# Four graph layers on one core: a new order of work on each engine, and the last layer's maximum and product in one operation

### What does this kernel compute?

```python
# layer 0
weight = adj * jnp.exp(jnp.einsum('bqd,bkd->bqk', query, keyt))
weight = weight / jnp.sum(weight, axis=2, keepdims=True)
return jnp.einsum('bqk,bkd->bqd', weight, value)
# layer 1
return (adj @ x) @ w
# layer 2
agg = jnp.einsum('bij,bjf->bif', adj, x) / jnp.maximum(deg, EPS)
return jax.nn.relu(jnp.concatenate([x, agg], axis=2) @ W.T)
# layer 3
Xw = X @ Wv + bv
e = jax.nn.leaky_relu(sj[:, None, :] + si[:, :, None] + ab[0], negative_slope=0.2)
alpha_matrix = A * jnp.exp(e)
transition = alpha_matrix / (jnp.sum(alpha_matrix, axis=-1, keepdims=True) + 1e-12)
for k in range(3):
    H = H + Xk @ Wk[k] + bk[k]
    Xk = jnp.einsum('bij,bjd->bid', transition, Xk)
return jax.nn.relu(H)
# between the layers
h = jnp.maximum(_layernorm(x, axis=-1), 0.0)
x = x + layer(h, adj, ...)
```

### What does the change do?

The strings of the stages behind the first layer and of the start are written anew. The step `L` is gone: `exp3` computes exp(0.8 si + sj) from `si8`, and exp(0.2 sj) for each block once (`esj`), and `product3` takes the maximum of both and multiplies by the adjacency in one operation for each block. `mul3_done` counts blocks now, not pairs. `res3a` waits for the copy of its term, and `right3` makes one scaled column instead of two.

```diff
@@ -56,36 +56,34 @@
-BLOCKS_PE = "O4 T0 O5 T1 J0 O6 T2 J1 T3 J2 O7 T4 J3 T5 J4 F0 T6 J5 F1 T7 J6 F2 J7 F3 F4 F5 F6 F7"
-BLOCKS_ACT = "N0 H0 N1 N2 H1 R0 N3 H2 R1 N4 H3 R2 N5 H4 R3 N6 H5 R4 H6 R5 N7 H7 R6 R7"
-BLOCKS_DVE = ("X0 S0 X1 S1 X2 S2 H0 X3 S3 H1 X4 S4 R0 H2 R1 X5 S5 H3 X6 S6 R2 H4 R3 X7 S7 H5 R4 H6 R5 "
-              "H7 R6 R7 Q0")
-
-
-
-
-WEIGHTS_PE = ("O4 T0 O5 T1 J0 O6 T2 J1 I0 T3 J2 T4 I1 O7 J3 I2 T5 I3 G0 J4 G1 T6 J5 I4 T7 J6 G2 I5 J7 "
-              "G3 I6 G4 I7 G5 V0 G6 V1 V2 V3 G7 V4 V5 V6 V7")
-WEIGHTS_ACT = ("N0 H0 N1 N2 H1 R0 N3 H2 R1 N4 H3 R2 N5 H4 R3 N6 C0 N7 H5 G0 R4 H6 E0 H7 G1 R5 R6 E1 W0 "
-               "G2 R7 E2 C1 W1 G3 E3 G4 W2 E4 G5 W3 E5 W4 E6 G6 W5 E7 W6 G7 W7 K0 K1 K2 K3")
-WEIGHTS_DVE = ("X0 S0 X1 S1 X2 S2 H0 X3 S3 H1 X4 S4 R0 H2 R1 X5 S5 H3 X6 S6 R2 H4 X7 S7 R3 L0 H5 R4 H6 "
-               "L1 H7 P0 R5 R6 L2 P1 R7 W0 L3 P2 W1 L4 P3 W2 L5 P4 W3 L6 P5 W4 L7 D0 Y0 Y1 Y2 Y3 P6 W5 "
-               "P7 W6 W7")
-WEIGHTS_POOL = "N0 N1 N2 N3 N4 N5 N6 N7 S0 S1 S2 S3 S4 K4 K5 K6 K7 S5 S6 S7 B0 B1"
-
-TAIL_PE = "E0 E1 T4 E2 T5 E3 J4 T6 J5 T7 F4 J6 F5 J7 F6 F7"
-TAIL_ACT = "N4 N5 H4 N6 H5 N7 R4 H6 R5 H7 R6 R7"
-TAIL_DVE = "X4 S4 X5 X6 S5 X7 S6 S7 H4 H5 R4 H6 R5 H7 R6 R7"
-
-FIRST_PE = "M0 T0 T1 M1 T2 T3 b0 b1 t0 T4 T5 t1 J0 T6 T7 o0 J1 t2 t3 c0 c1"
-FIRST_ACT = "N0 N1 N2 H0 H1 N3 H2 H3 N4 N5 N6 H4 t0 H5 N7 H6 t1 H7 R0 t2 R1 t3"
-FIRST_DVE = "S0 S1 S2 S3 S4 S5 S6 S7 H0 H1 M0 M1 H2 H3 C0 H4 H5 t0 H6 t1 H7 B0 G0 t2 t3 V0"
-
-
-LAST_PE = "T0 T1 E0 E1 E2 T2 E3 T3 F4 T4 F5 T5 F6 T6 F7 T7 O4 t0 t1 O5 t2 O6 t3 O7"
-LAST_ACT = "N0 N1 N2 H0 H1 K4 K5 K6 K7 N3 H2 N4 H3 N5 H4 N6 H5 N7 H6 H7 t0 t1 t2 t3"
-LAST_DVE = ("S0 S1 S2 K0 K1 K2 K3 S3 S4 D4 Y4 D5 Y5 H0 Y6 Y7 H1 S5 H2 S6 H3 S7 H4 H5 H6 X0 H7 X1 X2 "
-            "X3 X4 t0 t1 X5 t2 X6 t3 X7")
+BLOCKS_PE = "O4 O5 T0 T1 O6 T2 J0 T3 J1 O7 J2 J3 T4 F0 T5 F1 F2 T6 T7 J4 J5 F3 J6 J7 F4 F5 F6 F7"
+BLOCKS_ACT = "N0 N1 H0 H1 N2 N3 N4 H2 H3 R0 R1 R2 N5 N6 R3 H4 H5 N7 R4 H6 H7 R5 R6 R7"
+BLOCKS_DVE = "X0 S0 X1 X2 S1 S2 X3 X4 X5 H0 S3 S4 X6 H1 H2 H3 R0 S5 R1 X7 Q0 S6 R2 R3 S7 H4 H5 H6 R4 H7 R5 R6 R7"
+
+
+
+
+WEIGHTS_PE = ("O4 T0 O5 T1 J0 T2 O6 T3 J1 J2 T4 I0 O7 J3 I1 J4 I2 T5 T6 I3 G0 G1 J5 T7 J6 G2 J7 I4 G3 G4 I5 I6 I7 "
+              "G5 G6 V0 V1 V2 V3 G7 V4 V5 V6 V7")
+WEIGHTS_ACT = ("N0 H0 N1 N2 N3 R0 H1 H2 H3 N4 R1 R2 N5 H4 N6 R3 R4 C0 H5 H6 N7 E0 R5 G0 H7 G1 R6 W0 R7 E1 G2 C1 E2 "
+               "W1 E3 W2 W3 E4 E5 W4 W5 G3 E6 E7 G4 G5 W6 W7 K0 K1 K2 G6 G7 K3")
+WEIGHTS_DVE = ("X0 S0 X1 X2 S1 S2 X3 H0 S3 X4 X5 S4 H1 H2 H3 S5 X6 S6 R0 H4 R1 X7 S7 R2 H5 R3 R4 H6 P0 H7 R5 W0 R6 "
+               "P1 R7 P2 W1 P3 W2 W3 P4 P5 W4 W5 D0 Y0 Y1 Y2 Y3 P6 P7 W6 W7")
+WEIGHTS_POOL = "N0 N1 N2 N3 N4 N5 N6 N7 B0 S0 S1 S2 S3 S4 S5 S6 K4 K5 K6 S7 K7 B1"
+
+TAIL_PE = "E0 E1 T4 E2 T5 J4 E3 T6 J5 T7 F4 J6 F5 J7 F6 F7"
+TAIL_ACT = "N4 H4 N5 N6 R4 H5 N7 H6 R5 R6 H7 R7"
+TAIL_DVE = "X4 S4 X5 S5 X6 X7 S6 S7 H4 R4 H5 R5 H6 H7 R6 R7"
+
+FIRST_PE = "T0 T1 M0 M1 T2 b0 b1 T3 o0 c0 T4 T5 t0 T6 T7 t1 J0 t2 t3 c1 J1"
+FIRST_ACT = "N0 N1 N2 H0 N3 N4 H1 H2 H3 N5 N6 N7 H4 H5 t0 H6 H7 t1 t2 t3 R0 R1"
+FIRST_DVE = "S0 S1 S2 S3 S4 S5 S6 S7 H0 M0 M1 C0 H1 B0 H2 G0 H3 H4 H5 H6 H7 t0 t1 t2 t3 V0"
+
+
+LAST_PE = "T0 T1 E0 E1 E2 T2 E3 T3 T4 F4 T5 F5 T6 F6 T7 F7 t0 t1 O4 O5 O6 t2 t3 O7"
+LAST_ACT = "N0 N1 H0 K4 K5 H1 N2 N3 N4 K6 K7 H2 H3 H4 N5 N6 N7 H5 H6 H7 t0 t1 t2 t3"
+LAST_DVE = ("S0 S1 S2 S3 K0 K1 S4 K2 K3 D4 Y4 D5 Y5 Y6 S5 Y7 S6 S7 H0 H1 H2 H3 H4 H5 H6 H7 X0 X1 X2 X3 X4 X5 t0 "
+            "t1 t2 X6 t3 X7")
 def gnn_program(nc, x_d, adjT_d, Wq_d, Wk_d, bq_d, bk_d, WvT_d, bv_d, w1_d, w2_d,
@@ -173,8 +171,8 @@
         g0 = sb("g0", [P, 1])
         s0 = sb("s0", [P, 1])
         g = sb("g", [P, NB])
-        sj8 = sb("sj8", [P, NB])
-        sj2 = sb("sj2", [P, NB])
+        sj = sb("sj", [P, NB])
+        esj = sb("esj", [P, NB])
         den = sb("den", [P, NB])
         esi = sb("esi", [P, NB])
         rden = sb("rden", [P, NB])
@@ -206,7 +204,7 @@
         res_done, res_read = sem("res_done"), sem("res_read")
         den_done, rden_done, x2_done, out_done = sem("den_done"), sem("rden_done"), sem("x2_done"), sem("out_done")
         si_done, si_read = sem("si_done"), sem("si_read")
-        leaky_done, e3_done = sem("leaky_done"), sem("e3_done")
+        esj_done, e3_done = sem("esj_done"), sem("e3_done")
         mul3_done, whi_done, wlo_done = sem("mul3_done"), sem("whi_done"), sem("wlo_done")
         r3_done, sj_done, esi_done = sem("r3_done"), sem("sj_done"), sem("esi_done")
         gh_done, g1_done, own_done = sem("gh_done"), sem("g1_done"), sem("own_done")
@@ -290,7 +288,7 @@
                     sp.wait_ge(mul_done, i * NT + 2 * (s - 1))
                     sp.wait_ge(alo_done, i * NV + s - 1)
                 else:
-                    sp.wait_ge(mul3_done, i * NV + s - 9)
+                    sp.wait_ge(mul3_done, i * NT + 2 * (s - 9))
             def graph(i, more):
                 for s in range(2, 8):
@@ -515,15 +513,20 @@
             def exp3(i, v):
                 mb, n = pair(v)
-                act.wait_ge(sj_done, i * NB + mb.stop)
+                if v == 0:
+                    act.wait_ge(res_done, i * RES + L2 + NB)
+                    act.wait_ge(si_read, i * 2 + 1)
+                elif v == NV // 2:
+                    act.wait_ge(si_read, i * 2 + 2)
+                if v < NV // 2:
+                    act.wait_ge(sj_done, i * NB + mb.stop)
+                    sc.activation(esj[:, mb], sj[:, mb], ACT.Exp, scale=0.2).then_inc(esj_done, 1)
                 for m in range(mb.start, mb.stop):
-                    act.wait_ge(leaky_done, i * NT + 2 * v + m - mb.start + 1)
-                    sc.activation(a_work[:, m, n], a_work[:, m, n], ACT.Exp,
-                                  bias=sj2[:, m:m + 1]).then_inc(e3_done, 1)
+                    sc.activation(a_work[:, m, n], si8[:, n], ACT.Exp, bias=sj[:, m:m + 1]).then_inc(e3_done, 1)
             def w_split(i, v):
                 mb, n = pair(v)
-                act.wait_ge(mul3_done, i * NV + v + 1)
+                act.wait_ge(mul3_done, i * NT + 2 * v + 2)
                 sc.copy(a_hi[:, mb, n], a_work[:, mb, n]).then_inc(whi_done, 1)
             def g1_copy(i, k):
@@ -627,8 +630,7 @@
                 dve.wait_ge(r3_done, i * NB + j + 1)
                 last = r3[:, j % R3_RING, D:D + 1]
-                ve_.tensor_scalar(sj8[:, j:j + 1], last, s0[:], 0.8, ALU.add, ALU.mult)
-                ve_.tensor_scalar(sj2[:, j:j + 1], last, s0[:], 0.2, ALU.add, ALU.mult).then_inc(sj_done, 1)
+                ve_.tensor_scalar(sj[:, j:j + 1], last, s0[:], None, ALU.add).then_inc(sj_done, 1)
                 dve.wait_ge(rhi_done, i * LNS + 3 * NB + j + 1)
                 ve_.tensor_tensor(r_lo[1][:, j, 0:D], r3[:, j % R3_RING, 0:D], r_hi[1][:, j, 0:D].bitcast(F32),
                                   ALU.subtract).then_inc(rlo_done, 1)
@@ -683,6 +685,7 @@
                 dve.wait_ge(rden_done, i * RDEN + len(ENDS) + 1 + n + 1)
             def res3a(i, j):
+                dve.wait_ge(g1_done, i * NB + j + 1)
                 ve_.scalar_tensor_tensor(out=term(G1, j), in0=ps[:, j % ACCS, 0:D], scalar=rden[:, j:j + 1],
                                          in1=term(G1, j), op0=ALU.mult, op1=ALU.add).then_inc(res_read, 1)
@@ -726,20 +729,15 @@
                                   ALU.subtract).then_inc(alo_done, 1)
             def product3(i, v):
+
                 mb, n = pair(v)
                 adj_loads(i, NV + v)
-                dve.wait_ge(e3_done, i * NT + 2 * v + 2)
-                ve_.tensor_tensor(a_work[:, mb, n], a_work[:, mb, n], adj_in[:, v % 2],
-                                  ALU.mult).then_inc(mul3_done, 1)
-
-            def leaky(i, v):
-
-                mb, n = pair(v)
-                dve.wait_ge(sj_done, i * NB + mb.stop)
-                dve.wait_ge(si_read, i * 2 + v // (NV // 2) + 1)
+                dve.wait_ge(esj_done, i * BPC + v % BPC + 1)
                 for m in range(mb.start, mb.stop):
-                    ve_.tensor_scalar(a_work[:, m, n], si8[:, n], sj8[:, m:m + 1], 0.0,
-                                      ALU.add, ALU.max).then_inc(leaky_done, 1)
+                    dve.wait_ge(e3_done, i * NT + 2 * v + m - mb.start + 1)
+                    ve_.scalar_tensor_tensor(out=a_work[:, m, n], in0=a_work[:, m, n], scalar=esj[:, m:m + 1],
+                                             in1=adj_in[:, v % 2, m - mb.start], op0=ALU.max,
+                                             op1=ALU.mult).then_inc(mul3_done, 1)
             def w_split(i, v):
                 mb, n = pair(v)
@@ -816,7 +814,7 @@
                         what(i, 1, j)
                 for l, res, order in ((1, res0, TAIL_DVE), (2, res1, BLOCKS_DVE), (3, res2, WEIGHTS_DVE)):
                     steps = {"X": res, "S": lambda i, j: stats(i, l, j), "H": lambda i, j: ht(i, l, j),
```

(2 more changed lines are left out.)

### What does the profiler show before the change?

One profiled execution on the slowest core, in us unless ns is written; L12 is line 12 of the kernel. 1 busy time (PEld: TensorE's weight loads), 2 busy tenths in 40 slices (PEclk: granted clock), 3 DMA queues, 4 the chain that ended last, 5 costly groups with the idle time before them and its releaser, 6 DMA issues.

```text
span 1589.6 us, 29234 instructions
## 1 busy us (share of the span) xinstructions
PE 1551.3 (98%) x11164; PEld 1444.5 (91%) x11164; DVE 1047.4 (66%) x2470; ACT 789.0 (50%) x1649; POOL 402.1 (25%) x888
## 2 busy tenths in 40 slices
PE   6999999999999999999999999999999999999999
PEld 5899998999989999899998999989999899998998
DVE  5655957559575586746867478674775738766484
ACT  4543736347363473534635355453654537455371
POOL 6122141222312222132322224122250222502211
PEclk9999999999999999999999999999999999999999
DMA  4210302103121031210211102120121201212021
GB/s 133 80 54 1 107 27 80 54 1 107 41 67 54 1 107 40 67 54 15 93 54 55 53 28 81 54 86 22 42 75 58 94 1 56 65 54 67 1 70 38
DMA packets 54986, 88.92 MB, mean 56 GB/s; under 512 B 3392, under 2 KB 21440, under 8 KB 54848
## 3 DMA queue, kind: packets, MB, share of 16 engines
q1 hardware_dynamic: 53472, 85.87, 16.7%
q10 hardware_dynamic: 1376, 1.18, 0.3%
HBM read 78.65 MB, written 8.39 MB: 55 GB/s over the span
## 4 chain that ended last, share of the span: by engine, by line
PE 65%; DVE 19%; DMA 5%; issue 5%; ACT 4%; POOL 2%; ACTq 0%; DVEq 0%; SPq 0%
PE ps L863 21%; PE ps L864 20%; PE ps L865 20%; DMA adj_in<-adjT_dram 5%; PE ps L875 3%; DVE a_work L732 3%; DVE a_lo L725 3%; DVE a_lo L747 2%; DVE a_work L741 2%; DVE p_lo L717 2%; DVE p_work L713 1%; ACT a_work L521 1%; POOL nmr L355 1%; POOL rstd L353 1%; DVE bn L608 1%
## 5 line engine op out<-in xcount | busy, mean ns | idle before, releaser
L863 PE MATMUL ps<-r_hi,a_hi 128*128 128x256 f32 (+1 forms) x2048 | 587.3, 287 | 5.5 <-DVE x L649 2.4
L865 PE MATMUL ps<-r_hi,a_lo 128*128 128x256 f32 (+1 forms) x2048 | 576.3, 281 | 0.0
L864 PE MATMUL ps<-r_lo,a_hi 128*128 128x256 f32 x2048 | 576.2, 281 | 0.0
L863 PEld LDWEIGHTS ps<-r_hi,a_hi 128*128 128x128 f32 x2048 | 385.6, 188 | 15.9 <-issue 11.7
L864 PEld LDWEIGHTS ps<-r_lo,a_hi 128*128 128x128 f32 x2048 | 387.5, 189 | 3.4
L865 PEld LDWEIGHTS ps<-r_hi,a_lo 128*128 128x128 f32 x2048 | 386.6, 189 | 0.0
L351 POOL TENSOR_SCALAR ve<-mv 128x1 f32<-128x1 f32 x248 | 47.7, 192 | 1076.3 <-DVE mv L610 1069.6
L453 ACT ACTIVATE h<-x,nmr,rstd 128x256 f32<-128x256 f32 x192 | 116.2, 606 | 205.5 <-POOL nmr L355 203.7
L614 DVE TENSOR_TENSOR ht_lo<-ps,ht_hi 128x256 fp32r<-128x256 f32 x256 | 106.9, 418 | 156.7 <-ACT ht_hi L458 156.3
L458 ACT CAST ht_hi<-ps 128x256 fp32r<-128x256 f32 x256 | 94.9, 373 | 140.0 <-PE ps L875 139.9
L863 PE MATMUL ps<-r_hi,p_hi 128*128 128x258 f32 x512 | 148.9, 291 | 13.1 <-DVE p_lo L717 12.7
(11 more groups left out here) (122 smaller groups left out, 3251.9 us busy)
## 6 DMA issues: line engine op xcount, KB each, us to landing
adj_in<-adjT_dram SPq DMA_DIRECT2D x128, 512.0 KB, 3.7
out_dram<-x SPq DMA_DIRECT2D x15, 512.0 KB, 3.0
x_in<-x_dram SPq DMA_DIRECT2D x7, 1024.0 KB, 5.7
x_in<-x_dram SPq DMA_DIRECT2D x4, 256.0 KB, 5.3
w_raw<-w_dram SPq DMA_DIRECT2D x1, 512.0 KB, 7.2
wk_raw<-wk_dram SPq DMA_DIRECT2D x1, 512.0 KB, 8.0
bk_raw<-bk_dram SPq DMA_DIRECT2D x1, 384.0 KB, 8.4
wk_raw<-wk_dram ACTq DMA_DIRECT2D x1, 256.0 KB, 3.8
```

Of the source, the lines that this page charges most:

```text
L863: mm(out, a_hi_, b_hi, start=first, stop=False)
L864: mm(out[:, 0:b_lo.shape[-1]], a_hi_, b_lo, start=False, stop=False)
L865: return mm(out, a_lo_, b_hi, start=False, stop=last)
```

### How fast was the old version?

| | |
|---|---|
| median of 3 runs | 1595.21 us (1593.71 to 1595.26) |
| the profiled execution's own time | 1591.38 us |
| its span | 1589.6 us |
| PE busy | 1551.3 us (98%) |
| DVE busy | 1047.4 us (66%) |
| ACT busy | 789.0 us (50%) |
| POOL busy | 402.1 us (25%) |
| mean granted TensorE clock | 0.999 of full speed |

### What happened to the run time?

The edit saved 1.5% of the run time.

The changed kernel takes 1569.14 us (median of 4 runs, 1568.39 to 1569.8) against 1594.46 us before (4 runs beside it, 1593.1 to 1595.26). The ratio is 0.9846, with a 95% interval of 0.9834 to 0.9859: about 25 us or 1.5% faster, where 1589 us had been predicted and 1582 to 1595 us given as the range.

The account below looks back on a forecast made before the run. The prediction took TensorE to bound the kernel almost everywhere the change acts. From 1595.2 us it took 2.6 (last layer's idle time), 2.5 (bias products' wait) and 1 (clock), giving 1589 us, range 1582 to 1595.

Parts of the forecast that it names:

- The bound that failed: Last layer, 350 to 385 us of one graph: TensorE regains at most its idle time, 5.2 us; half taken, 2.6 us.
- I take nothing for the new orders.: New orders in pairs lengthen some chains, but TensorE mostly has 1 to 3 us of work between producer and consumer: nothing.
- What the joined operation saves: Last layer, VectorE: two three-operand operations of 0.74 us replace 2.18 us for each pair, 5.6 us less for each graph.
- nearly all of this lies off the path: Last layer: nearly all of the 5.6 us of VectorE work saved for each graph does not shorten the kernel.
- The start: Start of the kernel, once: 2.5 us from a shorter wait of TensorE, and 1 us from the clock.
- the wait for the bias products: Start: TensorE waits 3.6 us for products VectorE does last; doing them earlier gains 2.5 us.
- The clock's 1 us: Start: the gap's stretch has a granted clock of 0.93, 1.75 us of 25; a shorter gap returns 1 us.
- The way to the other side: t0 and t1 wait for each graph's last split, some 1 us times 8, start gains nothing: 1600 us; chance of slower 0.09.

### Why was the prediction wrong?

**The outcome and its main cause.** The kernel became 25 us faster, 1594.5 to 1569.1 us. 18.8 us of it are waits of TensorE in one stage, from the residual of layer 2 to the aggregation of layer 3: 56.06 us before and 53.72 us after in each graph, for the same matmuls. They came from the order in which the work stood in the engines' queues, together with VectorE's backlog, and neither remedy does it alone. The joined maximum and product with the old order took 3.3 us more in that stage (1596.9 us in all). All new orders without it took 6.9 us less there (1580.0 us in all). Both together take 18.8 us less. In that stage the joined operation is worth 11.8 us once the order is new, and the new order 22.1 us once the joined operation is there. The rest lies in the start, whose new order alone gave 6.4 us.

**The bound that failed.** The prediction took TensorE's idle time in 35 us of the stage, 0.65 us for each graph, as the most that could come back, 5.2 us in all, and then took half. That step is wrong. A matmul of 256 columns is drawn 0.28 us long while the next can start 0.12 us behind it, so the profile's busy TensorE hides 0.16 us of each wait and all of the short ones. The stage lost 2.35 us to waits in each graph, and 0.76 us of them showed as idle. The Trainium skill's page "TensorE: Matmul & The Clock Gate" has two figures for this. A single bf16 matmul at full clock has a latency of (398 + N) / 2.4 ns (section "Single matmul latency"), an estimate of 272 ns for 256 columns by that page. The gap from one matmul to the next is N / 2.4 + 2.5 ns, which the page calls the isolated gap and not that of a stream with weight loads (section "Back-to-back issue gap"), an estimate of 109 ns. The trace, a stream of float32 operands with a weight load for each matmul, has 281 and about 119 ns, within 10 ns of the two estimates. A bound has to be drawn from start to start: 2.35 times 8 is 18.8 us.

**"I take nothing for the new orders."** The prediction put the new orders at nothing, since TensorE had work of 1 to 3 us between producer and consumer in most places. That was wrong for one stage and right for the three others. TAIL, BLOCKS and LAST took 122.3, 286.8 and 237.3 us after the change and 122.3, 286.8 and 237.4 us before; in the trace of before, counted from start to start, BLOCKS and LAST had no wait over 0.1 us, and TAIL only one at its first matmul, which the change left (0.57 and 0.59 us from start to start). LAST's new order was needed all the same: with only the last layer's stage in the new order GpSimd's splits came late, and LAST took 256.0 us. In the last layer's stage the chains had waits. With the joined operation and the old order, moving two of VectorE's splits ahead of work that waits (the sixth pair's ahead of a division that waits for TensorE, the first pair's ahead of the last projection's split) gave 5.5 us back in the stage, 452.1 to 446.6 us, and the kernel took 1591.5 us. VectorE had stood idle for 2.67 us in front of the division, the split behind it was ready for about the last 1.6 us of them, and TensorE waited 0.62 us for that split. This one move gave the gain; TensorE's wait at the first pair stayed, as it is for a copy that ScalarE does late. Which of the other moves, on which engine, give the rest of the order's 22.1 us is not shown, as they were only run together.

**What the joined operation saves.** Its work was sized well and its place on the path mis-read. 0.74 us was predicted for it and 747 ns measured. VectorE's busy time in the stage fell from 49.93 to 43.88 us, 6.05 us where 5.6 had been predicted; the eight scaled columns that are no longer made are in it too. That nearly all of this lies off the path was right with the old order, where it brought nothing. It was wrong with the new one: there VectorE's backlog was what TensorE waited for, 0.90 us in each graph at the fifth pair of blocks and 0.32 us at the last two projections. The small loss by the joined operation alone (3.3 us, 0.41 us in each graph) is in two places of its trace. 0.19 us is a longer wait for the sixth pair's split: ahead of it in VectorE's queue stands the seventh pair's product, which takes 1.32 us joined and 1.13 us plain. The other waits that grew, 0.09 us at the first pair and about 0.12 us at the sixth product for the later terms, fit ScalarE, which got four small exponentials in each graph and stood without a gap from 357 to 380 us; ScalarE's part was not tested by itself.

**The start.** 3.5 us were predicted for it, as 2.5 us of the wait for the bias products and 1 us of clock. The new order of the start alone gave 6.4 us (ratio 0.9963, 0.9949 to 0.9977). The wait fell from 3.57 to 0.46 us, 3.1 us where 2.5 had been predicted. The clock's 1 us did not show as a gain up to the first score: the granted clock from TensorE's first matmul to the first score was 0.93 over 23.4 us before and 0.84 over 21.1 us after. The size was off in part because one trace was taken for all: in five traces of the old order the wait was 3.6, 4.5, 4.7, 4.5 and 5.1 us, and the trace of before was the mildest. The first score starts at 33.4 us on average in these five and at 29.6 us in three traces of the new order, 3.9 us earlier; the rest of the 6.4 us is not traced.

**The way to the other side.** The prediction's case for a slower kernel was that the products t0 and t1 for the next graph, now ahead of the last accumulations, wait for the last split, some 1 us in each graph. They do not: that stage, LAST, takes 30.15 us in a graph after and 30.17 us before.

### What carries over to other kernels?

Measure TensorE's waits from start to start against the usual distance of that form, not from its idle time: at 98% busy this kernel still had 2.35 us of waits in a stage of 56 us. Less work on a helper engine and a better order can be worth little or less than nothing by themselves (3.3 us lost, 6.9 us gained) and 18.8 us together, so an experiment that changes only one of them may reject both. In a fixed queue look at what stands behind an operation that waits for the bottleneck engine, and put ahead of it whatever is ready and feeds that engine soon. A string that serves two stages is changed together with both.

### What was not expected of the hardware?

Behind a gap of 2 us TensorE's clock fell in some graphs and not in others. In the kernel with only the last layer's order new, the wait of about 2 us for GpSimd's split is followed in the second graph by a stretch of 5 us with a granted clock of 0.66, an average over the two levels, 1.2 and 2.4 GHz. In it matmuls of 256 columns start 0.21 us apart at the lower level instead of 0.12 us (windows, with the columns as above):

```profile
402.00:404.50 2.50, 0.74 (x7) 0.50 (x5) 1.41 (x5) 0.87 (x2) 1.73 (x5) 1.00 0.00 0
404.50:409.50 5.00, 4.99 (x29) 5.00 (x30) 0.42 (x1) 0.87 (x2) 4.73 (x7) 0.66 0.02 3
409.50:412.00 2.50, 2.50 (x24) 2.50 (x24) 0.78 (x3) 1.24 (x3) 2.50 (x5) 1.00 0.01 3
```

LAST took 33.7 us in three of the graphs, at a granted clock of 0.95, and 32.2 us in four, at 1.00, each time behind the same gap of 2.04 us from start to start. Without the gap it takes 30.2 us. So the gap costs about 2 us, and the clock behind it up to another 1.5 us where it falls.

ScalarE and VectorE overlap their operations as TensorE does, to a lesser degree. On ScalarE a cast of 128x1024 is drawn 1.22 us long in the trace of before, and the next operation starts 0.95 us after it (368.49 and 369.44 us). On VectorE the joined operation is drawn 0.75 us long, but two of them and the next split start within 1.32 us (360.50 and 361.82 us); the additions and the product that it replaces take 0.79 and 1.14 us in the same way (from 371.54 us in the trace of before). By that the change saves VectorE 0.61 us for each pair and not the 0.70 us that the durations gave.
